# Skip product of two quads in four 64x64 tiles, a fifth one-hot quad, box sums by row pairs, and a new order of the step

### What does this kernel compute?

```python
x = x + _L0_conv_ref(_gn(x), ...)
...
pooled = lax.reduce_window(x, 0.0, lax.add, (1, 1, WIN, WIN), (1, 1, 1, 1), 'SAME') / float(WIN * WIN)
hash_vals = jnp.abs(pooled).sum(axis=1)
idx = jnp.clip((hash_vals * 100.0).astype(jnp.int32) % NP1, 0, NP1 - 1)
emb = se_table[idx]
spatial_out = jnp.einsum('bhwc,oc->bohw', emb, se_proj_w) + se_proj_b[None, :, None, None]
xf = jnp.fft.rfft2(x, axes=(-2, -1), norm='ortho')
...
mhf_out = jnp.fft.irfft2(freq, s=(Hc, Wc), axes=(-2, -1), norm='ortho') + mhf_bias[None]
mag = jnp.abs(xf_lo).mean(axis=(1, 2, 3))
idx2 = jnp.clip((mag * 1000.0).astype(jnp.int32) % NP2, 0, NP2 - 1)
mod = sp_table[idx2]
...
fused = a * spatial_out + b * mhf_out + c * spectral_out
x_skip = jnp.einsum('bihw,oi->bohw', x, skip_w) + skip_b[None, :, None, None]
y = fused + x_skip
...
h1 = _gelu(jnp.einsum('bihw,oi->bohw', yn, mlp_w1) + mlp_b1[None, :, None, None])
h2 = jnp.einsum('bihw,oi->bohw', h1, mlp_w2) + mlp_b2[None, :, None, None]
return y + h2
```

### What does the change do?

The skip product of two quads is issued together, as four 64x64 products, each in a quarter of the array of its own. The odd quad's halves are exchanged for that (`place`): its even rows' channels are in the upper 64 partitions of y and the odd rows' in the lower; reloads, stores, table gathers and the inverse DFT's row order follow. Both quads' banks are taken and given back as a pair (`pair`, `waves`, `waves_end`, `y_out`). Five quads are one-hot and eleven are gathered; the row `mod` has a place of its own in the order. The three-row box sum adds each pair of rows once and then the third row to both. `lines` is loaded in two halves, the first at the end of the step before. The layer norm's small product goes to another bank, and the step has a new order.

```diff
-HOT = (2, 6, 10, 14)
+HOT = (2, 5, 8, 11, 14)
...
-up.0 lines.0 stats.8 stats.9 stats.10 stats.11 spread.0 down.0 up.1 stats.12 down.1 stats.13 up.2 stats.14
-down.2 up.3 stats.15 y.0 down.3 gn_parts.0 up.4 hot.0 y.1 up.5 down.4 up.6 gn_sums.0 y_out.0 down.5 gn.0 up.7
-down.6 norm.0 norm.1 norm.2 down.7 hot.1 y.2 norm.3 turn.0 turn.1 norm.4 turn.2 turn.3 dft1.0 norm.5 y_end.2
-box.0 norm.6 dft1.1 box.1 y_out.1 turn.4 dft1.2 dft1.3 turn.5 hash.0 box.2 turn.6 y.3 y_out.2 box.3 hash.1
-norm.7 norm.8 spread.1 dft1.4 box.4 norm.9 turn.7 hash.2 load.0 norm.10 y.4 turn.8 dft1.5 norm.11 spread.2
-dft1.6 y_out.3 dft1.7 hash.3 dft1.8 box.5 turn.9 box.6 norm.12 dft1.9 turn.10 hash.4 norm.13 hot.2 norm.14
-norm.15 hash.5 turn.11 box.7 y.5 hash.6 box.8 hash.7 dft1.10 box.9 y_out.4 turn.12 dft1.11 hash.8 turn.13
-box.10 dft1.12 hash.9 turn.14 turn.15 box.11 dft1.13 later_stats.0 dft1.14 hash.10 y.6 box.12 dft1.15 box.13
-up.8 hash.11 hot.3 hash.12 y_end.6 box.14 y_out.5 box.15 hash.13 hash.14 hash.15 t2.0 index.0 up.9
-later_stats.1 down.8 y.7 index_turn.0 spread.3 y_out.6 dft2.0 magnitude.0 down.9 mix.0 up.10 hot.4 y.8 load.1
-magnitude_sum.0 mix.1 down.10 y_out.7 mix.2 up.11 y.9 gate_mean.0 y_out.8 down.11 later_stats.2 up.12
-gate_hidden.0 later_stats.3 y.10 hot.5 gate_weights.0 later_stats.4 down.12 up.13 y_out.9 y_end.10 up.14 y.11
-y_out.10 down.13 up.15 later_stats.5 down.14 coef.0 hot.6 y.12 y_out.11 down.15 load.2 y.13 coef_turn.0
-x1_sum.0 y.14 y_out.12 y_out.13 hot.7 inverse.0 y_end.14 y.15 reload.0 y_out.14 y_last.0 later_stats.6
-later_stats.7 load.3 y_out.15 skip.0 skip.1 ln.0
+stats.8 stats.9 stats.10 gather.0 stats.11 up.0 stats.12 stats.13 y.0 stats.14 spread.0 up.1 down.0 up.2
+stats.15 gather.1 down.1 hot.0 gn_parts.0 up.3 y.1 down.2 down.3 up.4 gn_sums.0 spread.1 waves.0 gn.0 down.4
+up.5 waves_end.0 y_out.0 y_out.1 norm.0 down.5 up.6 pair.1 y.2 gather.3 hot.1 up.7 norm.1 gather.4 gather.6
+y.3 down.6 norm.2 down.7 norm.3 y_end.2 norm.4 norm.5 turn.0 turn.1 waves.1 dft1.0 turn.2 gather.7 waves_end.1
+dft1.1 y_out.2 turn.3 box.0 gather.9 norm.6 y_out.3 norm.7 dft1.2 turn.4 load.0 turn.5 dft1.3 box.1 pair.2
+turn.6 dft1.4 spread.2 dft1.5 norm.8 norm.9 y.4 hash.0 box.2 turn.7 dft1.6 norm.10 hot.2 y.5 norm.11 box.3
+hash.1 box.4 norm.12 hash.2 turn.8 gather.10 gather.12 dft1.7 later_stats.0 turn.9 hot.3 y_end.5 box.5 hash.3
+waves.2 hash.4 box.6 waves_end.2 dft1.8 y_out.4 box.7 norm.13 hash.5 spread.3 dft1.9 hash.6 turn.10 box.8
+later_stats.1 y_out.5 hash.7 turn.11 gather.13 turn.12 pair.3 norm.14 dft1.10 box.9 dft1.11 y.6 hash.8 norm.15
+box.10 late_lines.0 turn.13 y.7 turn.14 hot.4 box.11 waves.3 turn.15 hash.9 waves_end.3 hash.10 box.12 hash.11
+y_out.6 box.13 y_out.7 dft1.12 hash.12 pair.4 dft1.13 later_stats.2 dft1.14 y.8 dft1.15 hash.13 y.9 box.14
+box.15 hot.5 up.8 hash.14 hash.15 load.1 y_end.8 gather.15 t2.0 later_stats.3 up.9 index.0 waves.4 down.8
+hot.6 waves_end.4 y_out.8 up.10 down.9 index_turn.0 y_out.9 dft2.0 pair.5 up.11 magnitude.0 y.11 mix.0 hot.7
+spread.4 down.10 y.10 magnitude_sum.0 y_end.11 up.12 waves.5 later_stats.4 down.11 waves_end.5 hot.8 mix.1
+y_out.10 later_stats.5 down.12 y_out.11 mix.2 pair.6 y.12 mod.0 y.13 load.2 up.13 gate_mean.0 waves.6
+gate_hidden.0 down.13 waves_end.6 y_out.12 y_out.13 up.14 gate_weights.0 pair.7 hot.9 y.14 up.15 y.15 coef.0
+down.14 y_end.14 coef_turn.0 waves.7 down.15 waves_end.7 y_out.14 load.3 y_out.15 inverse.0 x1_sum.0
+later_stats.6 skip.0 ln.0 later_stats.7 reload.0 lines.0
...
+        def ring_turn(image, q):
+            turn = image.at(len(GATHERED), GATHERED.index(q))
+            return turn % RING, (turn // RING + 1) * 16 * ROWS_Q
+        def spread_turn(image, i):
+            turn = image.at(len(HOT), i)
+            return turn % 2, (turn // 2 + 1) * 16
...
+        def place(q, half):
+            to = half ^ q % 2
+            return slice(to * C, (to + 1) * C)
+        def each_row(rows_, at, step):
+            return bass.AP(rows_.tensor, rows_.offset + at, [rows_.ap[0], [step, 2], [2 * C, ROWS_Q // 2], [1, C]])
...
+            def load_lines(part):
+                for j in range(4):
+                    src = rows_dram.rearrange("(j g r) k c -> j g k r c", j=4, g=2)[j, part]
+                    quads = slice(part * QUADS // 2, (part + 1) * QUADS // 2)
+                    sp.dma_start(
+                        lines[32 * j:32 * j + 2 * MY, quads, :].rearrange("k q (t c) -> k (q t) c", c=C),
+                        src).then_inc(s_lines[part], 16)
...
             def store(image, q):
                 wait(sp, s_x1, image.at(QUADS, q + 1))
-                sp.dma_start(x1_dram[bass.ds(image.n, 1)].rearrange("a p n -> (a p) n")[:, quad_cols(q)],
-                             x1_ring[:, q % RING, :]).then_inc(s_stored[q % RING], 16)
+                to = x1_dram[bass.ds(image.n, 1)].rearrange("a p n -> (a p) n")[:, quad_cols(q)]
+                for at in (slice(0, C), slice(C, P)) if q % 2 else (slice(0, P),):
+                    sp.dma_start(to[place(q, at.start // C) if q % 2 else at, :],
+                                 x1_ring[at, q % RING, :]).then_inc(s_stored[q % RING], 16)
...
                     if name == "lines":
-                        wait(sp, s_rows_out, this.at(16, 16))
+                        wait(sp, s_rows_out, nxt.at(16, 16))
+                        wait(sp, s_y_mm, nxt.at(QUADS, -QUADS // 2))
+                        load_lines(0)
+                    if name == "late_lines":
                         wait(sp, s_y_mm, this.at(QUADS, 0))
-                        for j in range(4):
-                            src = rows_dram.rearrange("(j r) k c -> j k r c", j=4)[j]
-                            sp.dma_start(
-                                lines[32 * j:32 * j + 2 * MY, :, :].rearrange("k q (t c) -> k (q t) c", c=C),
-                                src).then_inc(s_lines, 16)
+                        load_lines(1)
...
-                mine = [t for t in tasks if t[0] == "y" and t[1] in GATHERED]
-                mine[MOD_AFTER:MOD_AFTER] = [t for t in tasks if t[0] == "magnitude_sum"]
-                for name, q in mine:
-                    if name == "y":
-                        k = GATHERED.index(q)
-                        slot = k % RING
+                for name, q in tasks:
+                    if name == "gather":
+                        slot, _ = ring_turn(this, q)
                         pool.wait_ge(s_index, this.at(1, 1))
-                        wait(pool, s_turned_in, this.at(len(GATHERED), k + 1 - RING))
+                        wait(pool, s_turned_in, this.at(len(GATHERED), GATHERED.index(q) + 1 - RING))
                         for r in range(ROWS_Q):
                             h = q * ROWS_Q + r
                             pool.indirect_dma_start(
-                                out=gathered[:, slot, r, :], out_offset=None, in_=table_dram,
+                                out=gathered[:, slot, r ^ q % 2, :], out_offset=None, in_=table_dram,
                                 in_offset=bass.IndirectOffsetOnAxis(ap=index[:, this.side, h:h + 1], axis=0),
                             ).then_inc(s_gathered[slot], 16)
-                    if name == "magnitude_sum":
+                    if name == "mod":
...
-            def skip(image, q):
-                nc.tensor.matmul(p_y[q % 2][:, :], skip_w[:, image.side, :], xs[:, image.side, quad_cols(q)],
-                                 start=True, stop=False, skip_group_check=True)
-            def wave(image, q, side):
-                if side and q in HOT:
+            def skip(image, p):
+                for q in (2 * p, 2 * p + 1):
+                    for half in range(2):
+                        rows_h = slice(half * C, (half + 1) * C)
+                        nc.tensor.matmul(p_y[q % 2][place(q, half), :], skip_w[rows_h, image.side, :],
+                                         xs[rows_h, image.side, quad_cols(q)],
+                                         start=True, stop=False, skip_group_check=True)
+            def embedded(image, q):
+                if q in HOT:
                     pe.wait_ge(s_hot_used, image.at(2 * len(HOT), 2 * HOT.index(q) + 2))
-                elif side:
+                else:
                     pe.wait_ge(s_turned_in, image.at(len(GATHERED), GATHERED.index(q) + 1))
+            def wave(image, q, side, last):
                 at = slice(side * C, (side + 1) * C)
                 return nc.tensor.matmul(p_y[q % 2][:, side * 2 * W:(side + 1) * 2 * W], lines[at, q, :],
-                                        cst("inv_w")[at, :], start=False, stop=(side == 1), skip_group_check=True)
+                                        cst("inv_w")[at, :], start=False, stop=last, skip_group_check=True)
...
                     if name == "skip":
-                        if q == 0:
-                            pe.wait_ge(s_weights, nxt.at(1, 1))
+                        pe.wait_ge(s_weights, nxt.at(1, 1))
```

(113 more changed lines are left out.)

8 lines of the change are left out of this document (2 added, 6 removed).

### Where does the old version spend its time?

The page is one execution under the profiler, slowest core; times in us unless marked ns, Lnnn a source line. Parts: engine busy times, 40 slices in busy tenths (PEclk is TensorE's granted clock), DMA queues, the critical chain, the costliest instruction groups (busy, mean ns, idle before and its releaser), DMA issues.

```text
span 2875.1 us, 47534 instructions
## 1 busy us (share of the span) xinstructions
PE 2431.9 (85%) x16250; PEld 1033.8 (36%) x16250; DVE 2306.4 (80%) x4987; ACT 1367.1 (48%) x2213; POOL 1558.5 (54%) x1556
## 2 busy tenths in 40 slices
PE   4588989898989898988889898989898864887777
PEld 2343434343434343433333333333343221333333
DVE  6686989797979788888888888878897556787777
ACT  3234444435343435353535353535353326787875
POOL 0467676767676757676767676767676720000000
PEclk9799999999999999999999999999999987999999
DMA  9136464747464646565555656564634221999999
GB/s 215 48 86 144 117 157 117 163 116 161 118 151 121 150 121 149 126 145 131 139 137 134 147 128 146 128 145 125 152 108 114 73 59 31 290 302 292 288 298 265
DMA packets 593115, 433.94 MB, mean 151 GB/s; under 512 B 126509, under 2 KB 519725, under 8 KB 585581
## 3 DMA queue, kind: packets, MB, share of 16 engines
q1 hardware_dynamic: 543213, 380.48, 50.4%
q0 software_dynamic: 49664, 50.44, 8.9%
HBM read 285.23 MB, written 145.50 MB: 150 GB/s over the span
## 4 chain that ended last, share of the span: by engine, by line
POOL 41%; issue 23%; PE 14%; DMA 10%; DVE 6%; ACT 5%; SPq 1%; POOLq 0%; ACTq 0%; DVEq 0%
POOL gathered L557 41%; DMA xs<-x_dram 5%; DMA out<-xs 3%; PE p_up L630 3%; PE p_down L640 2%; ACT turns L924 2%; ACT xs L927 1%; DMA gathered<-table_dram,index 1%; ACT arena L833 1%; PE p_y L614 1%; PE p_turn L640 1%; DVE xs L1297 1%; PE p_y L596 1%; PE p_y L605 1%; PE p_y L670 1%
## 5 line engine op out<-in xcount | busy, mean ns | idle before, releaser
L557 POOL DMA_INDIRECT gathered<-table_dram,index x1536 | 1543.6, 1005 | 472.6 <-issue 468.3
L833 ACT ACTIVATE arena<-p_up,fold 128x512 f32<-128x512 f32 x512 | 370.1, 773 | 613.3 <-PE p_up L630 566.8
L630 PE MATMUL p_up<-arena,params 64*128 64x512 f32 x1024 | 318.1, 697 | 99.3 <-ACT arena L833 49.8
L841 ACT ACTIVATE arena<-p_y,weights 128x512 f32<-128x512 f32 x256 | 176.5, 689 | 242.8 <-PE p_y L605 242.8
L596 PE MATMUL p_y<-xs,arena 128*128 128x512 f32 x512 | 288.1, 651 | 1.0 <-ACT arena L841 1.0
L640 PE MATMUL p_down<-arena,params 128*64 128x512 f32 x768 | 242.6, 658 | 35.2 <-ACT arena L833 33.3
L1113 DVE TENSOR_SCALAR arena<-arena,consts 125x1024 f16<-125x1024 f16 x512 | 220.4, 491 | 41.8 <-PE p_y L614 31.1
L614 PE MATMUL p_y<-arena 125*64 125x512 f16 x2048 | 246.6, 384 | 7.8 <-DVE arena L1113 7.3
L809 PE MATMUL p_y<-arena,turns 128*128 128x512 bf16 x768 | 194.2, 405 | 65.8 <-DVE xs L1297 50.2
L924 ACT ACTIVATE turns<-xs,lines 128x512 f32<-128x512 f32 x256 | 205.0, 801 | 81.1 <-DMA xs<-x_dram 77.9
L1065 DVE BATCH_NORM_STATS2 bn<-arena 128x6 f32<-128x512 f32 x256 | 173.9, 685 | 84.9 <-ACT arena L841 83.9
(11 more groups left out here) (266 smaller groups left out, 3470.8 us busy)
## 6 DMA issues: line engine op xcount, KB each, us to landing
xs<-in_x SPq DMA_DIRECT2D x128, 512.0 KB, 7.1
x_ring<-in_x SPq DMA_DIRECT2D x512, 128.0 KB
out<-xs SPq DMA_DIRECT2D x128, 512.0 KB, 7.7
x_dram<-x_ring SPq DMA_DIRECT2D x224, 256.0 KB
xs<-x_dram SPq DMA_DIRECT2D x56, 1024.0 KB, 9.1
gathered<-table_dram,index POOLq DMA_INDIRECT x1536
arena<-index_dram SPq DMA_DIRECT2D x64, 250.0 KB
waves_dram<-turns SPq DMA_DIRECT2D x256, 36.0 KB
```

The lines of the kernel that those rows point to most:

```text
L557: pool.indirect_dma_start(out=gathered[:, slot, r, :], out_offset=None, in_=table_dram, in_offset=bass.IndirectOffsetOnAxis(ap=index[:, th ...
L630: nc.tensor.matmul(p_up[half][:, :], par("up")[rows_h, :], y[rows_h, quad_cols(q)], start=True, stop=True).then_inc(s_up, 1)
L833: nc.scalar.activation(hidden[:, q % 2, half, :], p_up[half][:, :], ACT.Gelu, bias=fold[:, 3:4], scale=fold[:, 2:3]).then_inc(s_hidden, 1)
```

### What were the times without the change?

| what | value |
|---|---|
| median of 3 runs | 2905.76 us (2893.56 to 2905.99) |
| the profiled execution's own time | 2877.11 us |
| its span | 2875.1 us |
| TensorE matmul busy | 2431.9 us (85%) |
| VectorE busy | 2306.4 us (80%) |
| GpSimd busy | 1558.5 us (54%) |
| ScalarE busy | 1367.1 us (48%) |
| mean granted TensorE clock | 0.945 of full speed |
| chain that ended last | GpSimd 41%, issue 23%, TensorE 14%, DMA 10% |

### What was predicted before the run?

TensorE was taken to bound the first layer's step, VectorE close behind. Skip products 6 to 8 us less and one-hot quad 3.2 more gave about 4.5 us a step, 72 in 16 steps: 2835 us, range 2770 to 2900.

### What happened to the run time?

Faster: a run takes 6.2% less time than it did.

The kernel takes 2722.89 us (median of 4 runs, 2714.6 to 2726.95) against 2901.05 us before on the same chip: a ratio of 0.9384, 95% interval 0.9351 to 0.9418, or 178 us less.

The account below looks back on a forecast made before the run.

Parts of the forecast that it names:

- 12 us of TensorE idle time leave the new order a little to win: First-layer step: TensorE's 12 us of idle time leave the new order a little to win; no size of its own.
- The long share of GpSimd in the chain of waits is mostly work that keeps pace: First-layer step: gathers make TensorE wait only 20.4 us in 12.75 steps, 1.6 us a step; GpSimd otherwise keeps pace.
- A pair of quads should cost 1.25 to 1.5 us: Skip products: four 64x64 tiles running together make 10 to 12 us a step, 6 to 8 us less.
- That TensorE's saved work goes into the time one for one: First-layer step: TensorE's net 3 to 5 us less work shortens it, 4.5 us expected, 72 us in 16 steps.
- The fifth one-hot quad and the box sums: Per step: the quad costs TensorE 3.2 us more and VectorE 3.4 more; the box passes save VectorE 5 us.
- The strongest way to a slower end: Paired banks: next pair waits for two 0.69 us evacuations, 11 us a step, about 3010 us; slower had chance 0.14.

### Why the direction was right and the size far off

The forecast was 2835 us, 2770 to 2900; the kernel took 2722.89. It got faster, as forecast, but by 178 us where 72 had been summed up. A step fell from 141.1 to 132.2 us, 8.9 us where 4.5 had been forecast.

The main cause of the outcome is the new order of the step, with the pairs of banks and the earlier load of half of `lines` that belong to it. With these alone, one quad's skip products at a time, and the one-hot quads and box sums of before, the kernel took 2800.89 us, a ratio of 0.9612, or 3.9 of the 6.2%. The four tiles together bring another 2.0 (0.9583 without them, 0.9384 with them). The fifth one-hot quad and the box sums together change little (0.9612 to 0.9583 without the four tiles).

- **"12 us of TensorE idle time leave the new order a little to win": this step failed.** It was sized by nothing and put at under a microsecond a step. The order alone shortened the step from 141.1 to 135.6 us, with TensorE's busy time falling from 127.4 to 124.7 and its idle time from 13.7 to 10.9. Its waits for the gelu fell from 70.0 us to 22.3 in 1700 us, and those for gathers from 19.8 to none. Busy time of a fixed amount of work was taken as fixed, and it is not: the MLP's second products fell from 21.4 to 19.0 us a step, most of the fall in busy time (an estimate from the mean granted clocks, 0.958 before and 0.967 with the order alone, puts 1.2 of the 2.7 us down to the clock). At the start of a step TensorE ran the MLP's first product of a quad and at once the second, which needs the gelu of the first. From the timeline of the kernel before (start, us, instructions, idle time before them and its releaser):

```profile
1225.23 2.08 PE L630 MATMUL p_up<-arena,params 64*128 64x512 f32 x4 [2.99 <-DVE fold L1077]
1228.26 2.54 PE L640 MATMUL p_down<-arena,params 128*64 128x512 f32 x4 [0.95 <-ACT arena L833]
```

  and of the kernel after:

```profile
1157.79 2.08 PE L670 MATMUL p_up<-arena,params 64*128 64x512 f32 x4 [3.04 <-DVE fold L1123]
1159.80 1.11 PE L711 MATMUL p_y<-consts,gathered 128*128 128x128 f32 x4
1161.49 2.08 PE L670 MATMUL p_up<-arena,params 64*128 64x512 f32 x4 [0.58 <-ACT arena L872]
1163.50 1.97 PE L680 MATMUL p_down<-arena,params 128*64 128x512 f32 x4
...
1168.18 1.13 PE L670 MATMUL p_up<-arena,params 64*128 64x512 f32 x4 [0.62 <-ACT arena L872]
```

  Before, the second half of a second product starts only when its own gelu is done (at 1228.84 us, the gelu's end at 1228.79), so its two halves do not fully overlap (2.54 us); after, the transposes of a quad's embedding and the next quad's first product lie between, both gelus are done, and the halves run together (1.97). Those transposes can go there because they no longer wait for `lines`. With the MLP's first tasks put back to the old order the kernel took 2753.55 us, 36 us more, its step rose from 132.2 to 133.4, and the second products from 19.2 to 21.7 us a step.

- **"The long share of GpSimd in the chain of waits is mostly work that keeps pace": this step failed in part.** The 1.6 us a step that TensorE waited for gathers was right for that trace, but it was read as all that GpSimd cost. GpSimd was busy or waiting for `mod` the whole step: 96 gathers at 1.31 us (busy and issue, (1170.1 + 355.2) / 1161) are 126 us, and the wait for `mod` was 13.4. Moving only the fetch of `mod` behind all gathers took the kernel before to 0.9875 of its time, 36 us; leaving out 12 of 96 gathers took it to 0.9775, 65 us. The steady step fell by no more than 1.0 and 0.9 us in these, so within a step the 1.6 us were a fair price. What failed is the last image's step, which the forecast left out because it multiplied one step by 16: 123.0 us before, 112.1 with `mod` moved, 105.2 with the 12 gathers left out, 101.1 in the kernel after. The traces show 12 of the 36 and 34 of the 65 us; the others are not located.

- **"A pair of quads should cost 1.25 to 1.5 us": the mechanism was right, and the price was better.** A pair costs 1.11 us (113.6 us for 820 instructions, 8 a pair), what one quad cost before. TensorE's work in the skip products fell by 9 us a step and not by 6 to 8. The Trainium skill, "TensorEngine Tiling (Array Packing)", Tiling Modes, has four independent tiles of 64x64 in the array; the trace agrees, with 1.11 us for four products against 1.12 for one.

- **That TensorE's saved work goes into the time one for one was wrong.** With the skip products one quad at a time they took 8.3 us more a step, TensorE's busy time grew by 6.8 us and the step by only 3.8. With four one-hot quads TensorE has 3.2 us less to do a step, and the step fell by 0.5. VectorE is busy in 117.7 of the 132.2 us in the kernel after, and TensorE now waits for it and for a load of DFT results (`waves_dram`). VectorE itself waits for the reload of x, here in the kernel after, from 300 to 2000 us:

```profile
DVE x_ring L1083 <- DMA x_ring<-in_x: 59.2, 20, 4.7
```

- **The fifth one-hot quad and the box sums were priced well, as work of their engines.** The one-hot products of a quad took 3.9 us (249.0 / 64.5 quads; 3.8 forecast), the first box pass fell by 0.26 us in each of 16 quads (4.2 us, 5 forecast). In time the fifth quad cost nothing: with four, the kernel after takes 0.9380 of the time before, the same as with five, since the last step is then 17.7 us longer.

- **The strongest way to a slower end did not come.** That each pair of quads waits until ScalarE has emptied both banks was priced at up to 11 us a step; it is 2.9 us in 13 steps, and in the order other work lies between a pair's `waves_end` and the next `pair`.

What stays open: of the 112 us that the order alone gained, 36 are shown for `mod` and 20 to 36 for the MLP's first tasks, each measured in a different kernel. The remaining 40 to 56 us were not taken apart. VectorE's waits for y fit them (63.6 us before in 1700 us, 5.9 with the order alone, 9.5 after), but no run isolates that. The pairs of banks and the halved load of `lines` were not separated from the order, and the four tiles were not run in the old order, so what they would bring without the new one is not shown. The box sums alone were not run in the kernel after.

### What carries over to other kernels?

When an engine is busy 90% of a step, its idle 10% and the overlap inside its busy time are both set by the order, so list the waits one by one and ask which task could stand in each gap, and whether two halves that could overlap are started apart. An engine that has long waits in the middle of a queue of transfers is late behind them even if its consumer's own wait looks short; try moving that one item to the end first, here one number for 36 us. Price the first and last rounds of a pipeline apart from the steady step: they have other limits.

### What did the runs show of the hardware?

Each step has a wait of 3 us before the MLP's first product, and after it TensorE runs at half its clock for a while. Windows of the kernel before around one such wait (the stretch and its length; busy time and instructions of TensorE's products, its weight loads, VectorE, ScalarE and GpSimd; granted clock; DMA share; GB/s):

```profile
1215.00:1222.00 7.00, 5.91 (x26) 2.29 (x22) 2.82 (x6) 1.55 (x4) 5.36 (x6) 1.00 0.92 167
1222.00:1226.00 4.00, 1.01 (x4) 0.66 (x6) 3.23 (x16) 0.00 (x0) 3.09 (x4) 0.69 1.18 225
1226.00:1231.00 5.00, 4.05 (x10) 0.84 (x8) 2.50 (x5) 1.44 (x2) 3.78 (x5) 0.50 1.19 186
...
1241.00:1246.00 5.00, 5.00 (x26) 2.15 (x22) 3.94 (x7) 2.29 (x4) 3.78 (x5) 1.00 0.67 192
```

and of the kernel after:

```profile
1148.00:1154.00 6.00, 4.15 (x22) 1.79 (x20) 5.83 (x11) 2.57 (x6) 4.48 (x6) 1.00 0.46 122
1154.00:1158.00 4.00, 0.59 (x4) 0.51 (x6) 3.00 (x17) 0.00 (x0) 3.08 (x4) 0.66 1.18 225
1158.00:1163.00 5.00, 4.42 (x12) 1.54 (x12) 2.84 (x5) 1.45 (x2) 3.78 (x5) 0.50 1.12 233
...
1168.00:1173.00 5.00, 4.76 (x20) 1.46 (x20) 4.69 (x10) 1.51 (x4) 3.78 (x5) 1.00 0.77 221
```

All that TensorE ran between its last large product and the MLP's first, before:

```profile
1221.86 0.38 PE L683 MATMUL p_down<-ln,consts 128*128 128x2 f32 x2 [0.47 <-DVE ln L1069]
```

and after:

```profile
1154.37 0.38 PE L722 MATMUL p_box<-ln,consts 128*128 128x2 f32 x2 [1.80 <-DVE ln L1115]
```

The granted clock is 1.00 (2.4 GHz) ahead of the wait, falls within the window that holds it (0.69 and 0.66 in the mean), is 0.50 (1.2 GHz) behind it, and 1.00 again in the last window of each. The MLP's first product of a quad, four instructions, takes 2.08 us at 0.50 and 1.13 us at 1.00. In the kernel before, the last large product ended at 1221.4 us, 3.8 us ahead of the MLP's first, and TensorE ran just the two short instructions between; in the kernel after it ended at 1152.6, 5.2 us ahead. The change leaves the wait of 3 us as it was (36.1 us in 12 steps before, 39.4 in 13 after) and lengthens one ahead of it, here from 0.47 to 1.80 us: the layer norm's small product now waits for VectorE in every step (23.4 us in 13 steps; 3.3 us before). With the products behind it at half the clock, the wait costs more than its own 3 us.

The other thing that was not expected: two products that read different partition halves and write different halves of one PSUM bank ran together with two more that write a second bank: the four took 1.11 us, and one quad's two alone 1.08.
